# Linear attention with a mixture of experts on 8 cores: the K^T V product of a token tile emitted before the next tile's projections

### Which function is being tuned?

```python
x = L0_attn_x                                  # (4, 4096, 1024) f32
xn = _layernorm(x, axis=-1)
# _L0_attn_ref(xn, ...), 16 heads of 64:
K = jax.nn.elu((x @ Wk + bk).reshape(N, L, H, Dh)) + 1.0
V = (x @ Wv + bv).reshape(N, L, H, Dh)
KV = jnp.einsum('nshd,nshm->nhmd', K, V)
Ksum = K.sum(axis=1)
...                                            # Q, Z, Wo, two layer norms, a relu FFN
# _L0_ffn_ref(xn, ...): 8 experts, each token weighted 1/2 for two of them
y = jnp.maximum(x_flat @ W1e + b1e, 0.0) @ W2e + b2e
...
x = x + attention_block + expert_block
```

### What was edited?

`emit_kv(g - 1)` is emitted before `emit_T(g)` instead of after it. TensorE thus gets the order K^T V of tile g-1, transposes of g, projections of g; before it was transposes of g, projections of g, K^T V of g-1. VectorE's own order is the same, since `emit_T` has no VectorE instruction. ScalarE's order is the same too. All instructions and waits are otherwise kept.

```diff
             if g >= 1:
                 pg, ek, ev = pend.pop(0)
                 emit_elu(pg, ek, ev)
+                emit_kv(g - 1)
             ek, ev = emit_T(g)
             pend.append((g, ek, ev))
-            if g >= 1:
-                emit_kv(g - 1)
         pg, ek, ev = pend.pop(0)
         emit_elu(pg, ek, ev)
         emit_kv(NGL - 1)
```

### Where does the old version spend its time?

One profiled execution on the slowest core, in us unless ns is written; L12 is line 12 of the kernel. 1 busy time (PEld: TensorE's weight loads), 2 busy tenths in 40 slices (PEclk: granted clock), 3 DMA queues, 4 the chain that ended last, 5 costly groups with the idle time before them and its releaser, 6 DMA issues.

```text
span 6214.7 us, 55904 instructions; the slowest of 8 cores (6179.1 to 6214.7 us)
## 1 busy us (share of the span) xinstructions
PE 4908.6 (79%) x21665; PEld 2147.2 (35%) x21665; DVE 1784.7 (29%) x3367; ACT 1044.8 (17%) x2045; POOL 344.5 (6%) x661
## 2 busy tenths in 40 slices
PE   3455446999999999999999999999997442777732
PEld 1222212444444444444444444444442110333301
DVE  2222331222222222222222222222223237111163
ACT  2322322111111111111111111111111110111100
POOL 1000000000000000000000000000000000000000
PEclk8666668999999999998999999999998665999965
DMA  2000001222222222222222222222222110111103
GB/s 52 17 21 21 20 8 28 38 38 36 38 38 36 40 36 37 39 36 31 38 37 37 38 37 37 38 38 36 39 31 38 41 36 1 30 25 25 27 2 108
DMA packets 105683, 209.47 MB, mean 34 GB/s; under 512 B 12960, under 2 KB 13232, under 8 KB 105424
## 3 DMA queue, kind: packets, MB, share of 16 engines
q0 software_dynamic: 91056, 163.84, 17.1%
q1 hardware_dynamic: 14368, 42.06, 2.0%
HBM read 361.06 MB, written 8.39 MB: 59 GB/s over the span
## 4 chain that ended last, share of the span: by engine, by line
PE 76%; DVE 10%; ACT 6%; DMA 3%; issue 3%; POOL 0%; DVEq 0%; ACTq 0%; SPq 0%; POOLq 0%
PE ps L710 29%; PE ps L748 29%; PE ps L1047 4%; PE ps L1068 4%; PE ps L471 3%; PE ps L483 2%; DMA xt_b<-xs 1%; ACT h_b L1057 1%; PE ps L451 1%; DMA xtm_b<-xs 1%; PE ps L754 1%; DVE x_sb L1085 1%; DVE ln_t L1013 1%; DVE ln_t L1015 1%; DVE scol L412 1%
## 5 line engine op out<-in xcount | busy, mean ns | idle before, releaser
L710 PE MATMUL ps<-xnbf,w1s 128*128 128x512 bf16 x8192 | 1841.7, 384 | 53.7 <-DVE wb L695 32.4
L710 PEld LDWEIGHTS ps<-xnbf,w1s 128*128 128x128 bf16 x8192 | 802.8, 99 | 1059.1 <-issue 150.8
L748 PE MATMUL ps<-h_hi,w2s 128*128 128x512 bf16 x4096 | 936.1, 388 | 22.5 <-DVE acc L772 22.5
L748 PE MATMUL ps<-h_lo,w2s 128*128 128x512 bf16 x4096 | 906.5, 380 | 0.0
L772 DVE TENSOR_TENSOR acc<-acc,ps 128x512 f32<-128x512 f32 x992 | 615.3, 682 | 851.5 <-PE ps L748 535.2
L748 PEld LDWEIGHTS ps<-h_hi,w2s 128*128 128x128 bf16 x4096 | 407.6, 100 | 531.3 <-issue 90.8
L720 ACT ACTIVATE h_lo<-ps,eb_sb 128x512 bf16<-128x512 f32 x512 | 309.8, 688 | 1566.0 <-PE ps L710 1566.0
L748 PEld LDWEIGHTS ps<-h_lo,w2s 128*128 128x128 bf16 x4096 | 401.3, 98 | 484.3 <-issue 4.9
L720 ACT ACTIVATE h_hi<-ps,eb_sb 128x512 bf16<-128x512 f32 x512 | 309.8, 688 | 1468.9 <-PE ps L710 1468.9
L728 DVE TENSOR_TENSOR h_lo<-h_lo,wb 128x512 bf16<-128x512 bf16 x512 | 183.4, 421 | 960.2 <-ACT h_lo L720 960.2
L728 DVE TENSOR_TENSOR h_hi<-h_hi,wb 128x512 bf16<-128x512 bf16 x512 | 183.3, 421 | 902.0 <-ACT h_hi L720 902.0
(11 more groups left out here) (178 smaller groups left out, 2277.4 us busy)
## 6 DMA issues: line engine op xcount, KB each, us to landing
w1s<-ew_pk POOLq DMA_DIRECT2D x256, 256.0 KB, 3.5
w2s<-ew_pk POOLq DMA_DIRECT2D x256, 256.0 KB, 3.5
xtm_a<-xs SPq DMA_DIRECT2D x32, 512.0 KB, 3.3
xt_b<-xs SPq DMA_DIRECT2D x32, 256.0 KB, 2.6
w1s<-w_pk POOLq DMA_DIRECT2D x32, 256.0 KB, 3.6
w2s<-w_pk POOLq DMA_DIRECT2D x32, 256.0 KB, 3.5
xtm_b<-xs SPq DMA_DIRECT2D x16, 512.0 KB, 4.2
out<-otm_b SPq DMA_DIRECT2D x16, 512.0 KB, 2.9
```

Source lines behind the costliest of these rows:

```text
L710: self.em("T", lambda t, k=k, tt=tt, slot=slot: t.matmul(ps[tt][:], self.w1t(slot, k), self.xnbf[:, k * TOWN + tt * 512:k * TOWN + (tt + 1 ...
L748: self.em("T", lambda t, j=j, tt=tt, slot=slot, hreg=hreg, lp=last_plain: t.matmul(ps[4 + tt][:], self.w2t(slot, j), hreg[:, j * TOWN + tt ...
```

### How fast was the old version?

| | before |
|---|---|
| timed, median of 2 (us) | 6547.16 |
| the profiled execution's own time (us) | 6216.24 |
| its span, slowest core (us) | 6214.7 |
| TensorE busy, whole span | 79% |
| TensorE busy from 69.5 to 940 us (most of stage A) | 419.10 of 870.50 us, granted clock 0.68 |
| VectorE, ScalarE busy there | 257.16, 243.17 us |
| VectorE max(K, 0), L503, two halves | 1.29 us |
| ScalarE exp(K), L511, two halves | 1.08 us |
| VectorE min and add, L516, and V to SBUF, L522 | 1.29 us each |
| 16 matmuls by Wv (L483), and by Wk (L471), the tile from 308 us | 3.63 us and 5.92 us |
| 8 pairs of K^T V matmuls (L536, L539), first start to last end | 0.80 us (322.90 to 323.70) |

### What happened to the run time?

New time over old: 0.9499, so faster.

The changed kernel took 6010.38 us (median of 11 runs, 5873.73 to 6674.99) beside 6547.16 us before (10 runs, 6190.55 to 7051.78); the ratio is 0.9499, with a 95% interval of 0.9474 to 0.9523. In many executions of either kernel one die ran at a lower clock and took longer; the ratio is taken from the undisturbed ones, which took 6191 to 6196 us before and 5874 to 5900 us after.

What follows compares the result with a forecast made beforehand. The prediction took stage A's loop to be bound by a new circle of 17.3 us, with ScalarE's branch as long; 27.2 - 17.3 = 9.9 us over some 30 periods saves 300 us, giving 6247 us, range 5900 to 6300 us.

Steps and rivals of the forecast that it cites:

- closed circle: Stage A's serial loop of 27.30 us: projections of g, K^T V of g-1, VectorE's add, statistics of g+1; the change cuts it.
- The mechanism: Stage A: K^T V of g-1 starts earlier, so add and statistics of g+1 run beside projections of g; 9.9 us less per period.
- The forecast way to the slower side: Stage A: statistics and projections don't overlap, delayed transposes add 4.6 us to each of 30 periods: 6685 us; slower chance 0.02.
- The new loop: Stage A, V's copy to V's copy: K^T V 0.9, transposes and casts 4.4, Wk 6.5, max 1.5, exp to copy 4.0: 17.3 us.
- ScalarE's branch: Stage A: 0.9 + 4.1 to the last cast, 8.3 of statistics, then 4.0: 17.3 us, holding the loop if Wk takes 3.6.
- The base of the time: Whole kernel: 300 us saved from the timed 6547 us, giving 6247; from the profiled 6216 us, about 5915.

### Why was the prediction right, and where its numbers missed?

**The main cause.** The loop over the 32 token tiles of stage A was a closed circle: projections of tile g, then K^T V of g-1 on TensorE, then its add on VectorE, and only behind that add the statistics of g+1, for which TensorE idled. Emitting K^T V of g-1 ahead of the transposes of g opens it, and the statistics run beside the projections. A tile took 27.28 us before and 16.77 us after; 10.51 us on 30 tiles is 315 us, and the span fell by 316.1 us. In the timeline the add's wait for K^T V fell from 12.17 to 1.23 us. Waits of TensorE for the statistics in the kernel before, from 67.46 to 885.24 us (30 tiles; us in total, times, longest), and its wait ahead of K^T V in the kernel after, from 70.49 to 572.97 us (30 tiles):

```profile
PE ps L451 <- ACT xtm_a L432: 177.8, 16, 11.4
PE ps L451 <- ACT xn L437: 163.1, 14, 12.0
```

```profile
PE ps L536 <- DVE vtm L522: 67.5, 30, 4.0
```

So 340.9 us of idling became 67.5 us, which is 273 us of the 315. Nearly all of the rest is TensorE's own work, done at a higher granted clock (6 tenths before and 8 after, in the second to fourth slice of the span): in these 30 tiles the Wk matmuls were busy for 157.9 us instead of 182.5, and the transposes for 49.3 us instead of 65.2.

**The mechanism, that the gain is the overlap and not the order as such: right.** Four more kernels bear it out. With TensorE's order of before, but the add one tile later and ScalarE's square waiting for V's copy instead of for K^T V, the kernel took 0.9363 of the time before, at 14.69 us a tile. With the changed order, but the statistics made to wait for the projections, it took 1.0136 of it. With only the add moved the ratio was 0.9807, because ScalarE's wait for K^T V then held the square (11.29 us of idling); with only that wait moved it was 0.999. The prediction named only the add as what closes the circle and missed ScalarE's wait; in the changed kernel that made no difference. Either edge closes the circle, the change opened both at once because both hang on K^T V of g-1, and the two alone gave 0.0193 and 0.001 of the time for 0.0637 together.

**The forecast way to the slower side: rightly small, and its price was too high.** The prediction had said that without the overlap the transposes' wait for V's copy and K^T V would add 4.6 us a tile, or 138 us in all. The kernel built so was slower by a ratio of 1.0136 (1.007 to 1.0202), and its last add came at 1003.8 us instead of 905.3, 98 us later. In the tile between the transposes at 295.95 and at 326.66 us, 30.71 us for 27.30 before, the rise has these terms. The way from VectorE's first sum to the transposes was 15.18 us (311.48 to 326.66) instead of 10.16 (325.16 to 335.32), which is 5.0 us more and near the forecast term. The way from the transposes through Wk and Wv was 0.5 us longer. What the forecast had left out is that something also leaves the circle: K^T V and its adds no longer stand between the projections and the first sum, and that stretch was 0.1 us (311.37 to 311.48) instead of 2.2 (322.97 to 325.16).

**The new loop, forecast at 17.3 us: 16.77.** The sum went from V's copy over K^T V, transposes with casts, Wk, and max, exp and the rest, back to V's copy. In the tile from 314.06 to 330.93 us its terms are:

| term | forecast (us) | this tile (us) | mean of 31 tiles (us) |
|---|---|---|---|
| V's copy ends (319.44) to the transposes (320.34) | 0.9 | 0.90 | 0.95 |
| transposes and casts, to Wk (324.00) | 4.4 | 3.66 | 3.95 |
| Wk with bias, to the max (330.93) | 6.5 | 6.93 | 5.99 |
| max, exp, add and V's copy (314.06 to 319.44) | 5.5 | 5.38 | 5.89 |
| sum | 17.3 | 16.87 | 16.77 |

The mean column says what was mis-sized, and the misses cancel in part. The transposes took 0.45 us less: four of them take 0.64 us in place of 1.08 where they follow K^T V at a granted clock of 1.00 (319.65 to 320.50 us). Wk took 0.5 us less, mainly because in 7 of the 31 tiles its 16 matmuls ran at the upper clock, in 3.61 us. The last stretch took 0.4 us more, because in some tiles ScalarE was still at the statistics when the max was done. The old loop had been given as 27.30 us, entered the sum as 27.2 and measures 27.28. The saving was forecast at 9.9 us a tile and is 10.51, so 300 us were forecast and 315 measured, a ratio of 0.954 on 6547 us forecast and 0.9499 measured.

**ScalarE's branch as long as TensorE's: right.** The prediction had both at 17.3 us. After the change, exp waited for the max, which hangs on TensorE, in 16 of the 27 tiles from 100 to 550 us, for 10.4 us in all and at most 1.1 us in one. In the others it had no such wait, and ScalarE's own work came last. Waits of ScalarE in the kernel after in that stretch (waited for, us in total, times, longest):

```profile
ACT xnp L462 <- PE ps L451: 80.8, 28, 4.7
ACT xnbf L462 <- PE ps L451: 76.4, 26, 5.3
ACT scol L418 <- DVE scol L414: 45.2, 27, 1.7
ACT ktm L511 <- DVE elu_a L503: 10.4, 16, 1.1
```

The wait for the statistics' first sum, 191.1 and 60.1 us of the same stretch before, is absent. What is left of its long waits is for the transposes, which now stand behind V's copy.

The prediction also said that, if TensorE's clock rose and Wk took 3.6 us, ScalarE would still hold the loop, so that little more would come of it. The trace bears this out. Three instructions of the kernel after, in such a tile:

```profile
289.67 3.61 PE L471 MATMUL ps<-wk_sb,xnbf 128*128 128x512 bf16 x16 [1.22 <-ACT xnbf L462]
...
297.69 1.08 ACT L511 ACTIVATE ktm<-ps 128x512 bf16<-128x512 f32 x2
...
301.89 0.22 PE L536 MATMUL ps<-vtm,ktm 128*128 128x128 bf16 x1 [3.98 <-DVE vtm L522]
```

ScalarE comes to exp straight from the statistics, without idling, and TensorE idles for 3.98 us ahead of K^T V, where the tile after it has 1.72. The distance to the next tile's Wk matmuls is 17.64 us here (289.67 to 307.31), more than the mean of 16.75.

**What the order itself costs.** The kernel with TensorE's old order, the later add and the earlier wait is 2.08 us a tile faster than the changed one (16.77 - 14.69). Over 30 tiles, from the start of the second tile's Wk matmuls to that of the last, it took 438.6 us (67.80 to 506.40) beside 502.5 us. It idled for 10.2 us ahead of the transposes, and not at all ahead of K^T V, where the changed kernel idled for 67.5 us: that is 57 of the 64 us. Its transposes were busy for 39.3 us instead of 49.3. The Wk matmuls give it nothing: they were busy for 162.2 us beside 157.9. So the lead is nearly all the price of K^T V waiting for V's copy ahead of the transposes.

**The base of the time: the step that missed.** The prediction took 300 us off the timed median of 6547.16 us and so said 6247 us. That median stood on two executions, 6534.47 and 6559.85 us; the ten of the comparison reach down to 6190.55 us, near the profiled execution's own 6216.24. The kernel after had a median of 6010.38 us and came down to 5873.73. The difference was forecast well, the level was not. The two numbers of before that lay 331 us apart, timed and profiled, should have been given weight alike. The low end of the range, 5900 us, came from the profiled one: 6216 less 300 is about 5915 us, and the profiled execution after took 5900.1. That the median after lies in the range of 5900 to 6300 us is in part luck, since the executions after spread from 5873.73 to 6674.99 us: three of the eleven lie below the range and two above it.

### What carries over to other kernels?

When a loop is pipelined over tiles, follow each engine's order of emission as an edge of the graph: a cheap instruction (here the three adds of K^T V, 1.5 us in all) that waits for late work blocks everything emitted behind it on its engine, and an early chain of the next tile can be among that. Look for every edge of the circle before moving one: opening one of the two gave 0.9807, both gave 0.9363. Moving the producer earlier pays with its own inputs' wait; moving the consumer later had no such price here and was 2.08 us a tile better, though it needed the second edge opened by hand. Compare sums over many tiles before one tile's timeline is read: one tile of the changed kernel had the 16 Wk matmuls at 6.22 us, and the mean of 31 was 5.28.

### What did the runs show of the hardware?

**The Wk matmuls are faster in some tiles only, although TensorE is kept busier.** As a mean of the last 31 tiles the 16 matmuls by Wk took 6.07 us before and 5.28 us after; seven of the 31 took 3.61 us after, and none took less than 5.30 us before. In the tile from 314.06 to 330.93 us of the kernel after, TensorE idles for 1.72 us ahead of K^T V and for 1.06 and 1.28 us around the casts, and the granted clock falls in the second wave of transposes: it was 0.85 from 322.0 to 322.7 us, 0.50 from 322.7 to 328.0 and 1.00 again from 329.4 to 330.2. Stretches of the kernel after: us, then busy us (and count) of TensorE, its weight loads, VectorE, ScalarE and GpSimd, the granted clock, the DMA share and GB/s:

```profile
313.80:317.40 3.60, 3.60 (x18) 1.52 (x18) 2.01 (x4) 1.86 (x3) 0.00 (x0) 1.00 0.00 0
319.65:320.50 0.85, 0.81 (x18) 0.84 (x19) 0.00 (x0) 0.00 (x0) 0.00 (x0) 1.00 0.00 0
320.30:324.00 3.70, 1.36 (x14) 0.89 (x11) 2.64 (x5) 1.90 (x9) 0.00 (x0) 0.80 0.10 17
324.00:330.20 6.20, 6.20 (x17) 2.11 (x18) 1.37 (x2) 3.79 (x10) 0.00 (x0) 0.57 0.20 75
```

Wv and K^T V ran at 1.00 (2.4 GHz), Wk at a mean of 0.57: most of it was at the lower level of 1.2 GHz, after a stretch (320.3 to 324.0 us) in which TensorE was busy for 1.36 of 3.70 us at a mean of 0.80. The timeline shows the same in the starts of Wk's weight loads, 324.81, 325.24 and 325.66 us, about 0.43 us apart, while 16 Wv matmuls take 3.63 us, 0.23 us each. The Trainium skill, "TensorE: Matmul & The Clock Gate", section "Wait — 56ns, not 53.3ns?", gives 426.7 ns between matmuls of 512 columns at the lower level and 215.7 ns at the upper; by that figure the spacing of 0.43 us is the lower level, and the trace agrees. The higher clock alone doesn't make the loop faster: after each of the seven Wk stretches of 3.61 us TensorE idled for 3.20 to 3.98 us ahead of the next K^T V, where in the other tiles it idled for 1.72 to 2.52 us.
